# Two cross-attention layers on one core: a ring of three operand stacks in place of four in the first attention

## What was changed

The ring of `stack_k`, `stack_q` and their semaphores has three entries in place of four. Unit `8 i + w` uses entry `(8 i + w) % 3`. The load of a stack waits until the unit three before it has been scored, in place of the unit four before it. One memset each on GpSimd and VectorE and one small load at the start fall away with the fourth entry.

```diff
-        stack_k = [sb(f"stack_k{i}", [128, HU, LKP], BF16) for i in range(4)]
-        stack_q = [sb(f"stack_q{i}", [128, HU, LQ], BF16) for i in range(4)]
+        stack_k = [sb(f"stack_k{i}", [128, HU, LKP], BF16) for i in range(3)]
+        stack_q = [sb(f"stack_q{i}", [128, HU, LQ], BF16) for i in range(3)]
...
-        s_stack = [sem(f"stack_loaded{i}") for i in range(4)]
+        s_stack = [sem(f"stack_loaded{i}") for i in range(3)]
...
         def stack_count(i, w):
-            return STACK * (UPI // 4 * i + w // 4 + 1)
+            return STACK * ((UPI * i + w) // 3 + 1)
+
+        def ring(i, w):
+            return (UPI * i + w) % 3
...
             def load_stack(i, w):
-                s, u, n = w % 4, w % 2, PB * i + w // 2
+                s, u, n = ring(i, w), w % 2, PB * i + w // 2
                 if u == 0:
                     wait(sp, s_bias, n + 1, apart=True)
                 wait(sp, s_kp, 12 * (UPI * i + w + 1), apart=True)
-                wait(sp, s_scored, SLOTS * (UPI * i + w - 3), apart=True)
+                wait(sp, s_scored, SLOTS * (UPI * i + w - 2), apart=True)
...
-                    wait(pool, s_stack[(w - 2) % 4], stack_count(i, w - 2), apart=True)
+                    wait(pool, s_stack[ring(i, w - 2)], stack_count(i, w - 2), apart=True)
...
-                    wait(pool, s_stack[(2 * b + 1) % 4], stack_count(i, 2 * b + 1), apart=True)
+                    wait(pool, s_stack[ring(i, 2 * b + 1)], stack_count(i, 2 * b + 1), apart=True)
...
             def max_scores(i, w, pair):
-                s = w % 4
+                s = ring(i, w)
...
             def exp_scores(i, v, slot):
-                s = v % 4
+                s = ring(i, v)
```

More of the change, by code:

```diff
@@ L818, in attention0 @@
                    (bk_sb[:], bk[:]), (ident[:], ident_d[:])]
-        MEMSETS = 14
+        MEMSETS = 12
         block = ctx.enter_context(nc.Block())
@@ L846, in _ @@
             sp.wait_ge(s_init, MEMSETS)
-            sp.wait_ge(s_ones, 64)
+            sp.wait_ge(s_ones, 48)
             def body(i):
@@ L863, in _ @@
         def _(pool):
-            for x in range(4):
+            for x in range(3):
                 nc.gpsimd.memset(stack_k[x][:, :, LK:LKP], 0.0).then_inc(s_init, 1)
@@ L938, in body @@
                             act.wait_ge(s_mt, UPI * i + v + 2)
-                            nc.scalar.copy(stack_q[(v + 1) % 4][96:100].rearrange("p (a h) q -> p a h q", h=2),
+                            nc.scalar.copy(stack_q[ring(i, v + 1)][96:100].rearrange("p (a h) q -> p a h q", h=2),
                                            ex[0][96:100, :].rearrange("p (a h q) -> p a h q", a=4, h=2)[:, :, :, 0:LQ]
```

## What the kernel has to compute

```python
q = (layer_norm(x) @ q_w + q_b)            # 32 x 56 x 256, 16 heads
k = ctx @ k_w + k_b                        # 32 x 1500 x 256
v = ctx @ v_w + v_b
scores = where(mask, (q @ k.T) / sqrt(16), finfo.min)
out = softmax(scores) @ v                  # then out @ cproj_w, MLP, second layer
```

## Where the time went without the edit

| | before |
|---|---|
| median of three runs | 3291.38 us |
| the profiled execution's own time / its span | 3297.73 us / 3295.9 us |
| mean granted TensorE clock over the span | 0.974 of full speed |
| PE busy, whole span | 3046.0 us (92%) |
| DVE / ACT / POOL busy, whole span | 2078.6 / 1532.5 / 1518.6 us |
| DMA queue q1 (issued by SyncE) | 384.83 MB, 47.7% of 16 engines' span |

### One profiled run, no edit

The page is one execution under the profiler, slowest core; times in us unless marked ns, Lnnn a source line. Parts: engine busy times, 40 slices in busy tenths (PEclk is TensorE's granted clock), DMA queues, the critical chain, the costliest instruction groups (busy, mean ns, idle before and its releaser), DMA issues.

```text
span 3295.9 us, 105884 instructions
## 1 busy us (share of the span) xinstructions
PE 3046.0 (92%) x43840; PEld 1912.1 (58%) x43840; DVE 2078.6 (63%) x5324; ACT 1532.5 (46%) x3511; POOL 1518.6 (46%) x1442
## 2 busy tenths in 40 slices
PE   2799999999999999945999999999999999999998
PEld 1466666666666666633566666666666666666555
DVE  5344444444444444423777887788778877888786
ACT  0133333333333333321555555556555655555555
POOL 0555555555555555505344453445354535453540
PEclk7999999999999999976999999999999999999999
DMA  5777777777777676651333343433333333333331
GB/s 132 155 164 166 165 161 164 162 163 166 165 165 164 153 163 160 145 136 48 99 84 101 96 112 85 112 89 109 88 109 95 103 95 105 92 102 95 100 76 35
DMA packets 304438, 402.33 MB, mean 122 GB/s; under 512 B 187884, under 2 KB 207212, under 8 KB 303960
## 3 DMA queue, kind: packets, MB, share of 16 engines
q1 hardware_dynamic: 278736, 384.83, 47.7%
q10 hardware_dynamic: 25224, 10.74, 1.6%
HBM read 150.05 MB, written 16.52 MB: 51 GB/s over the span
## 4 chain that ended last, share of the span: by engine, by line
PE 38%; DVE 12%; SPq 3%; issue 1%; ACTq 1%; DMA 1%; ACT 0%; POOL 0%; DVEq 0%
DVE a_mx L1580 8%; PE a_pv L1791 8%; PE a_ex L1766 7%; PE a_mx L1750 6%; PE a_ex L1769 6%; PE a_pj L1803 4%; PE a_pj L1833 3%; PE a_pj L1840 2%; SPq L1298 2%; PE a_pj L1821 1%; DVE a_pair_max L1580 1%; SPq L1283 1%; DVE a_act_t L1638 1%; PE a_ex L1778 1%; DVE a_act_t L1644 1%
## 5 line engine op out<-in xcount | busy, mean ns | idle before, releaser
L1580 DVE CUSTOM_DVE_ANT_0 a_mx<-a_mx,a_mask_f 128x500 f32<-128x500 f32 x1536 | 1000.3, 708 | 317.6 <-PE a_mx L1750 315.7
L1467 ACT ACTIVATE a_probs<-a_ex 128x448 f32<-128x448 f32 x1536 | 724.2, 545 | 491.5 <-PE a_ex L1769 489.9
L987 DVE TENSOR_REDUCE a_neg_max<-a_mx 128x1 f32<-128x1500 f32 x256 | 440.5, 1721 | 505.7 <-PE a_mx L1012 505.7
L1769 PE MATMUL a_ex<-a_stack_q,a_stack_k 112*128 112x224 bf16 (+1 forms) x3072 | 550.9, 260 | 0.0
L935 ACT ACTIVATE a_probs<-a_ex 128x448 f32<-128x448 f32 x768 | 363.3, 549 | 399.0 <-PE a_ex L1024 399.0
L1766 PE MATMUL a_ex<-a_i,a_stack_m 120*128 120x448 bf16 x1536 | 547.3, 356 | 0.0
L1365 POOL TENSOR_SCALAR a_mask_f<-a_mask_f 128x1500 f32<-128x1500 f32 x32 | 127.5, 3986 | 706.7 <-DMA a_mask_f<-in_amask 706.6
L1078 PE MATMUL a_pj<-a_ctxt,a_w_sb 128*128 128x512 f32 (+1 forms) x768 | 375.5, 612 | 44.8 <-DVE a_identb L956 38.1
L1064 PE MATMUL a_pj<-a_w_sb,a_ctxt 128*128 128x256 f32 (+1 forms) x1536 | 384.9, 393 | 5.9 <-ACT a_v_sb L919 2.7
L1769 PEld LDWEIGHTS a_ex<-a_stack_q,a_stack_k 112*128 112x128 bf16 (+1 forms) x3072 | 301.7, 98 | 144.1 <-issue 0.7
L1750 PE MATMUL a_mx<-a_stack_k,a_stack_q 48*128 48x500 bf16 x1536 | 342.9, 380 | 38.9 <-DVE a_pair_max L1580 35.4
(11 more groups left out here) (132 smaller groups left out, 3837.1 us busy)
## 6 DMA issues: line engine op xcount, KB each, us to landing
a_stack_k<-a_k_parts SPq DMA_DIRECT2D x384, 375.0 KB
a_ctxt<-in_ctx_t SPq DMA_DIRECT2D x64, 1500.0 KB, 6.6
a_stack_k<-a_mask_p SPq DMA_DIRECT2D x256, 164.1 KB
a_stack_k<-a_k_parts SPq DMA_DIRECT2D x1536, 23.4 KB
a_mask_f<-in_amask SPq DMA_DIRECT2D x64, 328.1 KB
a_kmask<-in_kmask SPq DMA_DIRECT2D x32, 187.5 KB, 7.6
a_stack_q<-q_stack SPq DMA_DIRECT2D x64, 84.0 KB
q_stack<-a_q_parts SPq DMA_DIRECT2D x192, 28.0 KB, 1.9
```

The source lines that it names most:

```text
L987: nc.vector.tensor_reduce(neg_max[w % 2][:, pair:pair + 1], mx[:, :, 0:CH], AX.XY, ALU.max, negate=True).then_inc(s_mxd, 1)
L1467: nc.scalar.activation(probs[t % NP][:], ex[slot % 3][:, 0:COLS], ACT.Exp).then_inc(s_exp, 1)
L1580: nc.vector.tensor_tensor_reduce(out=mx[j][:, 0:CH], in0=mx[j][:, 0:CH], in1=mask_f[x][:, c * CH:(c + 1) * CH], scale=1.0, scalar=-3.40282 ...
L1769: mm = nc.tensor.matmul(dst[:, g * 4 * LQ:(g + 1) * 4 * LQ], stack_k[s][0:ROWS_EXP[g], g, keys], stack_q[s][0:ROWS_EXP[g], 4 * g:4 * g + 4 ...
```

## A guess before measuring

It took the first attention as bound by TensorE, busy 41.57 of 42.80 us a batch. No steady stall and a prologue shorter by well under 1 us left the time unchanged: 3,292 us, 8 times in 10 between 3,283 and 3,318.

## Timing with the edit

Change in run time: -0.49%.

The changed kernel takes 3278.62 us (median of five runs, 3276.38 to 3281.57) against 3295.18 us (3288.92 to 3301.03) for the kernel before: ratio 0.9951, 95% interval 0.9934 to 0.9968, faster by about 16 us. The two profiled executions have spans of 3276.2 and 3295.9 us, 19.7 us apart.

The account below looks back on a forecast made before the run.

Parts of the forecast that it names:

- No stall in steady state, so the time stays: First attention: later stack loads make TensorE wait for nothing, so the time stays; within 0.2% was given 0.60.
- The loads fit: First attention: even stack's load has about 17 us, odd's about 17.5, against 14.8 needed; 2 to 3 us to spare.
- The way to slower: Context load sharing engines with the odd stack stops TensorE 3.6 us a batch, giving about 3,400 us; slower overall 0.28.
- The prologue shorter by well under 1 us: Kernel start: one memset and one small load less on two engines save well under 1 us.

## Afterwards

### Why the prediction was wrong

**The main cause.** The change is 16 us faster because it moves the loads of the stacks away from moments at which TensorE needs its own code. In the kernel before TensorE pauses for want of instructions: its waits under "issue", time in which it waits for nothing that the profile shows, are 21.0 us between 200 and 1360 us. Each of the 13 pauses of over 0.8 us ends 1.39 to 1.71 us after a 16 KB packet of the instruction queue q8, and from pause to pause TensorE starts 254 to 255 matmuls and weight loads for each packet that lands. After, the waits under "issue" are 5.0 us. With four stacks and only the later start of the loads the kernel took 3279.45 us (ratio 0.9948, 0.9932 to 0.9965), the whole gain. With the copies into the stacks cut to 64 of 1,500 keys it took 3262.83 us, and no such pause was left: it is their traffic that delays the code. Against that run the steady part of before (from ScalarE's copying out of the first unit to that of the 61st) is 30.7 us longer, and 28.4 us of it are matmul steps that end 1.15 to 1.85 us after a packet of q8; in the changed kernel 8.0 of 8.2 us are.

**"No stall in steady state, so the time stays" is the step that failed.** The prediction took a TensorE that is busy 41.57 of 42.80 us for one that has nothing to win, and asked only whether later loads would make it wait more. The waits that were already there, put at nothing, were the gain: the same row leaves 1.23 us idle in a batch, about 38 us over 31 batches, and the steady 60 units went from 1243.47 to 1221.01 us, 22.5 us less. They were to be read in the list of TensorE's waits before, a row of 15.1 us under "issue" ahead of probability matmuls, some of it between two matmuls with no semaphore between them.

**The loads fit: right in the steady part.** Each stack's load was given about 17 us and 14.8 us of need; between 200 and 1360 us no row shows TensorE waiting for a stack. The way to slower, a context load that shares the engines with the odd stack and costs 3.6 us a batch, did not come: the context landed after 10.1 us, not 6.3, and TensorE waited neither for it nor for the stack.

**The end of the stage: left out.** The last units have no projections beside them, and a unit takes 10.8 us there, less than a load: that of the last stack is issued at 1378.10 and read at 1392.95, 14.9 us later. TensorE waits 2.5 us for it and 1.8 us on issue, and right after that its granted clock is down. The stretch between the copying out of the 61st and of the 62nd of the 64 units grows from 10.78 to 16.64 us (mean granted clock 0.79, where it was 1.00); of these 5.9 us, 2.3 are busy time of TensorE for the same 316 matmuls, 3.6 idle time. The waits of the changed kernel, 1360 to 1420 us:

```profile
PE a_mx L1015 <- DMA a_stack_q<-q_stack: 2.5, 1, 2.5
...
PE a_pv L1050 <- issue: 1.8, 1, 1.8
```

**"The prologue shorter by well under 1 us": mis-sized, by how much is open.** The first unit is copied out at 162.30 us after the change, 4.6 us earlier than in the profile of before; five more kernels with the old start of the program, four loads of ones first, have it at 164.69 to 167.39, so 2.4 to 5.1 us. VectorE's wait for the identity matrix, which stands behind the loads of ones on the DMA engines, falls from 19.64 to 15.52 us. With four stacks and one load of ones put back in time that wait was 14.96 us, so the load is what it waited for; but the load still had to be made, and the kernel took 3294.45 us, ratio 0.9994 (0.9983 to 1.0005). How much of it reaches the end isn't resolved: the changed kernel (0.9951) and the one with the later start alone (0.9948) have the same ratio within their intervals.

**Which placement helps is only partly settled.** With the even loads alone later the kernel took 3295.95 us, with the odd ones alone 3295.23 us, and with each odd load held until the even one had landed 3294.73 us: all as before, with pauses that moved or stayed. Only both together gained. With the odd loads alone the steady part was 5.8 us shorter, but the end of the stage took 6.0 us back. In those three neither a later start of one load, nor a gap between the two loads, nor a shorter queue was enough. A reading that fits is that TensorE runs out where several code loads in a row fall into busy DMA while it goes through its code fast: in the 10 us from the last quarter of the odd unit, where projections are rare, it starts about 480 matmuls and weight loads, nearly two packets of code. That was worked out from the trace and is not shown: no run changed the density of the code alone.

### What to carry to other kernels

An engine that is 97% busy can still have time to give: read what its idle time is put down to, and where it is "issue" between two instructions with no semaphore between them, look for a packet of its instruction queue in the DMA view of that microsecond. In this unrolled program the code comes over the same DMA engines as the data, so a bulk copy that nobody waits for stops the busiest engine, and a later start of it was faster than an early one. Size a ring by the slack at both ends of its stage too, where units can be shorter than a load.

### What the runs showed of the hardware

- Copies between tiles in SBUF that TensorE did not stand waiting for cost it 30.7 us of a 1243 us stretch, at a DMA share of 0.71; at 0.22 the pauses were gone. The share alone does not tell: with the later starts it was 0.71 too, and the cost was 8.2 us.
- TensorE starts again 1.39 to 1.71 us after the packet of code has ended, in all 13 pauses of over 0.8 us of the kernel before, and these pauses lie a whole number of packets of 254 to 255 matmuls and weight loads apart.
- One load of ones, 93.8 KB in four partitions, held back the load of the identity matrix behind it by 4.1 to 4.7 us, where a whole stack of 2.3 MB keeps the DMA engines busy for about 12 us. Why so small a load is so dear was not tried.
- Between 1383.3 and 1392.9 us of the changed kernel, where the two waits of 1.84 and 2.51 us lie, TensorE is busy 4.72 of 9.60 us. In the 5.1 us after them its granted clock is 0.52, close to the lower of its two levels (1.2 GHz), and six max matmuls take 1.46 us in place of 0.82:

```profile
1383.30:1392.90 9.60, 4.72 (x156) 3.14 (x156) 4.16 (x7) 3.12 (x8) 0.00 (x0) 0.90 0.86 187
1392.90:1398.00 5.10, 5.05 (x88) 3.34 (x88) 1.72 (x1) 1.94 (x4) 0.00 (x0) 0.52 0.02 3
```
